# Unread matrix products in the TensorE waits of two short attentions

## The diff under test

A new helper issues products of the bf16 unit matrix with the tile of ones, read as bf16, into a PSUM bank whose content nobody reads afterwards. In the head 3 (causal) or 6 of them run ahead of the turns of the normalised x, and one of 256 columns behind each turn but the last. In the ticks listed in `UNREAD` 3, 5 or 16 of 512 columns run at the end of the tick's TensorE work, in bank pP. Ahead of the first of those TensorE waits until all keys are copied out of pP, and in the first attention also for ScalarE's six copies of the context.

```diff
@@ -139,13 +139,23 @@
         load_table(nc, m, then)
 
 
-def ln_tensor(nc, pe, m, q, banks, src=None):
+def unread_products(nc, m, bank, n, columns=512):
+
+    ones = m.ones[:, :].bitcast(BF16)
+    for _ in range(n):
+        nc.tensor.matmul(bank[:, 0:columns], m.ident16[:, :], ones[:, 0:columns], start=True, stop=True,
+                         skip_group_check=True)
+
+
+def ln_tensor(nc, pe, m, q, banks, src=None, idle=None):
 
     src = m.XN if src is None else src
     for b in range(B):
         pe.wait_ge(q.norm, b + 1)
         nc.tensor.transpose(banks[b // HB][:, (b % HB) * T:(b % HB + 1) * T], src[:, b, :],
                             m.ident[0:T, 0:T]).then_inc(q.xT, 1)
+        if idle is not None and b < B - 1:
+            unread_products(nc, m, idle, 1, 256)
 
 
 def ln_scalar(nc, act, m, q, banks, affine=None):
@@ -967,6 +977,7 @@
 
         S_AT, NT_AT, PV_AT, TM_AT, TURN_AT, PROJ_AT = 5, 3, 8, 9, 10, 11
         LAST = 2 * (B - 1) + PROJ_AT - 1
+        UNREAD = {0: 5, 1: 16, 2: 5, 3: 5, 4: 5, 5: 3, 6: 3, 7: 3} if causal else {3: 5, 4: 5, 5: 3, 6: 3, 7: 3}
 
         def at(b, tick):
             return 2 * b + tick - (1 if b == B - 1 else 0)
@@ -1306,7 +1317,8 @@
                                                    m.ctx_tm[0:T, b, 0, 0:D], m.ident[0:T, 0:T])
                         if b % HB == HB - 1:
                             last.then_inc(s_cx, 1)
-                ln_tensor(nc, pe, m, q, [pS[:, 0, :], pS[:, 1, :]])
+                unread_products(nc, m, pM[:, 0, :], 3 if causal else 6)
+                ln_tensor(nc, pe, m, q, [pS[:, 0, :], pS[:, 1, :]], idle=pM[:, 1, :])
                 pe.wait_ge(s_w, 1)
                 if causal:
                     pe.wait_ge(s_cxs, 2)
@@ -1447,6 +1459,15 @@
                         last = nc.tensor.transpose(early_bank[i][:, k * 128:(k + 1) * 128],
                                                    m.ctx_tm[:, B - 3 + i // 3, 4 * (i % 3) + k, 0:D], m.ident[:, :])
                     last.then_inc(s_ct, 1)
+
+                def fill_wait(t):
+                    if t not in UNREAD:
+                        return
+                    if t == min(UNREAD):
+                        pe.wait_ge(s_ks, 2 * NQ)
+                        if not causal:
+                            pe.wait_ge(s_ca, BY_SCALAR)
+                    unread_products(nc, m, pP, UNREAD[t])
 
                 def query_product():
                     pe.wait_ge(s_nb, B)
@@ -1500,6 +1521,7 @@
                             gru_turned(1)
                         if t == N + 7:
                             gate_product()
+                    fill_wait(t)
 
 
 def out_selector(m, g):
```

## The program it belongs to

```python
x = x + _L0_attn_ref(_layernorm(x), Wq, Wk, Wv, Wo)          # 4 key heads, each for 4 query heads; all keys
...                                                           # slot attention, mixture, regrouped attention
x = x + _L1_xattn_ref(_layernorm(x), ctx, ctx, Wq, bq, ...)   # 16 key heads, biases, causal: keys 0..99 of ctx
...                                                           # seven more sublayers

def _L1_xattn_ref(queries, keys, values, Wq, bq, Wk, bk, Wv, bv, Wo, bo):
    q, k, v = ...                                             # projections with biases, split into heads
    sm = jnp.einsum('nlhd,nshd->nlhs', q, k) / math.sqrt(D)
    sm = jnp.where(causal_mask[None, :, None, :], -jnp.inf, sm)
    attn = jnp.einsum('nlhs,nshd->nlhd', jax.nn.softmax(sm, axis=-1), v)
    return attn.reshape(N, L, H * D) @ Wo.T + bo
```

## Where the time went without the edit

| | |
|---|---|
| time, median of three runs | 1110.2 us (1110.14 to 1110.24) |
| span of the profiled execution | 1106.3 us |
| PE busy | 899.7 us, 81% of the span, 6163 instructions |
| VectorE busy | 741.0 us, 67% |
| ScalarE busy | 583.1 us, 53% |
| L0a, maximum scores | from 18.8 us to 67.3 us of the span |
| L1x, maximum scores | from 467.5 us to 520.8 us of the span |

### Its profile

One profiled execution on the slowest core, in us unless ns is written; L12 is line 12 of the kernel. 1 busy time (PEld: TensorE's weight loads), 2 busy tenths in 40 slices (PEclk: granted clock), 3 DMA queues, 4 the chain that ended last, 5 costly groups with the idle time before them and its releaser, 6 DMA issues. The chain is left out here.

```text
span 1106.3 us, 18228 instructions
## 1 busy us (share of the span) xinstructions
PE 899.7 (81%) x6163; PEld 555.5 (50%) x6163; DVE 741.0 (67%) x2036; ACT 583.1 (53%) x1770; POOL 242.7 (22%) x356
## 2 busy tenths in 40 slices
PE   6997999999795462679766799794777999999997
PEld 3446999998463130425543377373672233333333
DVE  6568777877573896446576644623557888898863
ACT  5785777777323200413454434452353777777784
POOL 4004455554100113202120000322501111111110
PEclk9599999999897685658876899796795899999999
DMA  9600000000004500000001000562122011111000
GB/s 231 153 19 1 2 1 2 2 1 2 1 1 57 62 0 15 16 0 2 1 1 54 1 1 1 165 170 56 21 41 67 1 27 27 27 27 21 2 1 15
DMA packets 76185, 35.81 MB, mean 32 GB/s; under 512 B 35236, under 2 KB 74572, under 8 KB 76093
## 3 DMA queue, kind: packets, MB, share of 16 engines
q1 hardware_dynamic: 73724, 33.61, 13.7%
q0 software_dynamic: 896, 0.63, 0.2%
q10 hardware_dynamic: 1472, 0.41, 0.2%
HBM read 24.42 MB, written 11.05 MB: 32 GB/s over the span
## 5 line engine op out<-in xcount | busy, mean ns | idle before, releaser
L493 DVE TENSOR_REDUCE L3x_NMP<-L3x_pM 128x1 f32<-128x361 f32 x384 | 178.2, 524 | 20.0 <-PE L3x_pM L726 19.2
L647 ACT ACTIVATE L3x_E<-L3x_pS 128x400 f32<-128x400 f32 (+1 forms) x375 | 164.5, 509 | 47.3 <-PE L3x_pS L750 46.3
L726 PE MATMUL L3x_pM<-ctx_tm 64*128 64x361 bf16 x384 | 103.6, 340 | 14.0 <-DVE L3x_NMP L493 9.7
L750 PE MATMUL L3x_pS<-ctx_tm 64*128 64x400 bf16 (+1 forms) x375 | 105.5, 350 | 1.6 <-POOL ctx_tm L437 1.2
L1787 ACT ACTIVATE L0x_E<-L0x_E,ctx_r 128x100 f32<-128x100 f32 x288 | 105.1, 369 | 0.5 <-DVE L0x_E L1667 0.5
L767 PE MATMUL L3x_pO<-L3x_E,CT 128*32 128x400 f32 (+1 forms) x768 | 85.1, 515 | 0.6 <-ACT L3x_E L647 0.4
L726 PEld LDWEIGHTS L3x_pM<-ctx_tm 64*128 64x128 bf16 x384 | 30.2, 96 | 109.5 <-DVE L3x_NMP L493 90.4
L1913 PE MATMUL L0x_pU<-ctx_tm,L0x_E 128*100 128x129 f32 x576 | 67.8, 273 | 1.1 <-POOL L0x_E L1596 1.1
L1596 POOL TENSOR_TENSOR L0x_E<-L0x_E,L0x_RZ 128x1200 f32<-128x1200 f32 x24 | 52.6, 2193 | 72.3 <-DVE L0x_RZ L1692 72.3
L1901 PE MATMUL L0x_pS<-L0x_QS,CT 128*128 128x100 f32 x576 | 68.4, 275 | 0.0
L1901 PEld LDWEIGHTS L0x_pS<-L0x_QS,CT 128*128 128x128 f32 x576 | 66.2, 192 | 0.4 <-ACT L0x_QS L1779 0.4
(11 more groups left out here) (681 smaller groups left out, 2120.6 us busy)
## 6 DMA issues: line engine op xcount, KB each, us to landing
ctx_tm<-in_ctx SPq DMA_DIRECT2D x8, 704.0 KB
ctx_tm<-key_terms SPq DMA_DIRECT2D x16, 270.8 KB, 4.3
key_terms<-ctx_tm SPq DMA_DIRECT2D x42, 90.2 KB
ctx_tm<-in_L_ffn_wi SPq DMA_DIRECT2D x4, 512.0 KB, 7.5
ctx_tm<-in_L_ffn_wo SPq DMA_DIRECT2D x4, 512.0 KB
ctx_tm<-query_terms SPq DMA_DIRECT2D x16, 75.0 KB, 3.6
slots_in<-L2a_zeros SPq DMA_DIRECT2D x8, 129.0 KB
L2f_XS<-slots_in SPq DMA_DIRECT2D x4, 258.0 KB, 3.0
```

Source lines behind the costliest of these rows:

```text
L493: nc.vector.tensor_reduce(NMP[:, p, i // NC4, a, i % NC4:i % NC4 + 1], v, AX.X, ALU.max, negate=True).then_inc(s_mr, 1)
L647: nc.scalar.activation(E[0:r, n % EB, :], score_bank(n)[0:r, 0:NG * T], ACT.Exp, scale=SCALE8).then_inc(s_e, 1)
L726: nc.tensor.matmul(pM[:, n % 3, 0:CW], key_rows(QS, a)[:, b, p, 128 * x:128 * x + 128], key_rows(KS, a)[:, b % KB, c, p, :], start=True, s ...
L750: nc.tensor.matmul(score_bank(n)[0:NW[k], 0:NG * T], key_rows(KS, a)[:, b % KB, k % 4, p, 128 * (k // 4):128 * (k // 4) + NW[k]], key_rows ...
```

## On the chip

Faster: a run takes 1.6% less time than it did.

The changed kernel takes 1090.88 us, median of four runs (1088.48 to 1093.96), for 1110.17 before: a ratio of 0.9835, 95% interval 0.9817 to 0.9852. Single runs scatter: 23 runs of the kernel before on one chip went from 1104.9 to 1118.0 us.

The account below looks back on a forecast made before the run. The prediction took TensorE at half clock, taking turns with VectorE in the second short attention, as the limit. Saving 9.0 us in its ticks, about 1 in the head and near zero in the first attention gave 1100.5 us, between 1095 and 1107.

Parts of the forecast that it names:

- the first attention comes out near zero: First attention, from tick 3: ten products cost up to 5 us; five ticks shrink from 18.0 to about 14.8 us.
- The second attention: Second short attention, ticks 2 to 9: if the clock holds, 21.8 us for 30.8, 9.0 saved.
- the product: One unread product of 512 columns on TensorE: an estimated 0.26 us at full clock, 0.52 at half.
- The 1 us forecast for the head: Head of the second attention: about 1 us saved on top of the ticks' 9.0.
- busy 1.88 of 3 us: Second attention, eight ticks from 474.70 to 505.49 us: TensorE's claimed busy time at a granted clock of 0.50.
- The prediction's strongest way to slower: Both attentions: products do not hold the clock, run at 0.52 us, lengthen by about 20 us to 1130; slower: 0.09.

## Review

### Why the prediction was wrong

**The main cause of the outcome** is the granted clock in both short attentions. The unread products in the ticks (the steps of the pipeline, two for each batch) keep TensorE at 2.4 GHz where it ran at 1.2 GHz. In the second attention the granted clock around tick 2 is 1.00 for 0.50, and ticks 2 to 9 take 20.4 us for 30.8. With every product cut to 16 columns, in the same order behind the same waits, the kernel took 1110.21 us, ratio 1.0002 (0.9982 to 1.0022). With full-width products in the ticks alone it took 1092.2, ratio 0.9841 (0.9813 to 0.987), for 0.9835 of the whole change.

**The step that failed: the first attention comes out near zero.** The prediction read from the one trace before that the clock is down when the first products run in tick 3, that TensorE has hardly a gap there, that ten products cost up to 5 us until the clock is back, and that this would use up what five later ticks give. With the change in the first attention alone the kernel took 1103.56 us, 5.9 less than before (ratio 0.9947, 0.9923 to 0.9971). With the change in the second alone it took 1096.27 us, which lies inside the predicted range.

Two things differed. First, the fall that lasts from 24 to 50 us is one course among several. Four of the kernels traced have the first attention of before up to tick 3: in two of them the granted clock was 0.50 from 26 to 29 us, in the other two it was 1.00. The prediction rested on one draw of these. In all three kernels with full-width products in the first attention's ticks the clock was up when the first of them ran. With the whole change they ran at about 0.22 us from start to start, and ticks 3 and 4 took 5.2 us (28.19 to 33.37) where they took 5.7 (29.00 to 34.69) without them. What products do that meet a clock that is down there, as the prediction assumed, no trace shows.

Second, what the products do there is keep the clock from falling again. With products in the heads alone, TensorE was busy 2.02 of 3 us from 29 to 32 us and 2.69 from 32 to 35, so at full clock it has gaps there; the granted clock was 1.00, then 0.68, and 0.50 from 35 to 38. With the whole change it stayed at 1.00. The five ticks from 5 to 9 then took 12.55 us, less than the predicted 14.8 and 5.4 less than before. Over all profiles, the first attention's last output product in bank pP began at 85.2 to 87.9 us in the five without full-width products in its ticks and at 77.5 to 81.1 us in the three with them.

The Trainium skill, page "TensorE: Matmul & The Clock Gate", section "What's actually happening", says that the point at which the clock rises varies from run to run of the same kernel. The traces show such a variation of one program's first attention: with the change in the second attention alone the clock was back near 26 us, and in the trace before it came back near 51 (a granted clock of 0.81 from 50 to 53 us). The same section of the Trainium skill has the gate released by the engine's activity. Before the change the profile shows PE busy 3.00 of 3.00 us from 26 to 29 us and again from 47 to 50 at a granted clock of 0.50, so there the measurement decides, and a full busy column is no sign of full clock.

**The second attention: right in kind, sized 1.4 us short in its ticks.** The prediction had ticks 2 to 9 fall from 30.8 to 21.8 us, with the products filling the wait for VectorE's reduction; they took 20.4. The term that was too large is the product: 0.26 us by the difference of two rows, measured 0.217 from start to start (sixteen in 3.63 us, the last lasting 0.38: 3.25 over 15). So five end as the wait ends, and tick 2 took 2.47 us for the predicted 2.6; ticks 5 to 9 took 2.58 us on average for 2.8. The section "Wait — 56ns, not 53.3ns?" of the same page of the Trainium skill gives 215.7 ns for 512 columns back to back at full clock, which the trace bears out with 217. The 1 us forecast for the head was 1.1 (10.5 us before, 9.4 after, from the first weight turn to tick 0), of which ticks 0 and 1 give back 0.4 (8.0 us for 7.7): a wait of 0.83 us for ScalarE's copy of the keys now stands ahead of the first products.

The prediction's "busy 1.88 of 3 us" is the window around tick 2 alone. From 497 to 503 us, in ticks 8 and 9, PE was busy 3.00 of 3 us at a granted clock of 0.50, and these two ticks, which hold no products, went from 9.0 us to 5.2. The products are worth more than the waits that they fill.

**The prediction's strongest way to slower** was that the products do not hold the clock and cost their own time, 1130 us. No run showed it: the eight ticks took 20.4 or 20.5 us in all three kernels that kept the full-width products in every one of the second attention's ticks 0 to 7.

**What stays open.** With the change in the second attention alone the timed gain was 13.7 us (11.1 to 16.3), where its stretch of the trace is 11.1 us shorter. Products in the heads alone gave a ratio of 0.9984 (0.9962 to 1.0006): the 1 us that the second attention's head gains in the traces is not resolved in the time.

### What to carry to other kernels

Where an engine pair takes turns and TensorE idles about a microsecond in each turn, read the granted clock of that stretch beside the busy column; if it is 0.50, products that fit the idle time can be worth more than they cost, as they were here. Size them by the wait they fill at full clock, and do not expect the first few to hold the clock for the rest: with those of the first two ticks alone the clock was down again two ticks later, and 2.2 of the 10.4 us that the eight ticks behind them gain were left. A clock edge in one trace is one course among several; before a term hangs on it, look at more than one execution.

### What the runs showed of the hardware

TensorE stayed at half clock for some 24 us in which its busy column was nearly full (2.93 to 3.00 of 3 us in every window from 26 to 50 us of the trace before). The same program's clock fell near 24 us in one execution, and in a kernel whose first attention is unchanged it fell, rose near 26 and fell again near 32. Single runs of the unchanged kernel took 1104.9 to 1118.0 us.

One slow single run goes with a longer time at half clock. From the second attention's last output products to the first ones of the stage three behind it (L2x), a stretch whose program no run changed, the execution traced with products in the heads alone took 108.4 us; the other seven took 101.0 to 104.3. From 600.3 to 610.3 us of it, PE was busy 10.00 of 10 us at a granted clock of 0.50, where the same part of the others shows 0.82 to 0.90. That execution, at 1113.94 us, was the slowest of its kernel's ten (1105.49 to 1113.94). Whether the clock makes all of the scatter was not shown, as only one execution of each kernel has a profile.
